# Cross attention with a routed feed-forward: routing by batch, per-row notes, and two tiles ahead of the plan

## The chip, the cores and the metric

The kernel runs on one core of one Trainium2 chip. The metric is the device time of one launch in microseconds (us), lower is better. Three runs of the kernel before took 859.74, 860.9 and 861.03 us (median 860.9).

## The reference

```python
x = x + xattn(layernorm(x), ctx, mask)          # x, ctx: 4 x 512 x 512; the mask keeps some of 512 context rows
x = x + ffn(layernorm(x), router_weight, w_in, w_out, bias)
# ffn, with T = 2048 tokens and 8 experts:
logits = tokens @ router_weight.T
top_vals, top_idx = top_k(logits, 2); gates = softmax(top_vals)
for each expert e:
    a, b = split(tokens @ w_in[e].T); o = (silu(a) * b) @ w_out[e].T
    acc += gate[:, e] * o                        # the gate is 0 where e is not one of the token's two
out = acc + bias
```

Each token visits two of eight experts, so the feed-forward has 4096 rows of work. Worked out from the reference's inputs, the eight experts get 557, 582, 342, 411, 801, 614, 495 and 294 of them; rounded up to tiles of 128 rows this is 5+5+3+4+7+5+4+3 = 36 tiles. Expert 0 gets 133 rows of batch 0 and 144 of batch 1.

## The kernel before

Every product of fp32 matrices is made of three passes of fp32r matmuls (high by high, high by low, low by high). So each operand is split into a rounded part and a rest: ScalarE (ACT) writes the rounded part, VectorE (DVE) or GpSimd (POOL) the rest.

**Attention.** The 2048 tokens are 16 tiles of 128 rows (n = 0..15, four per batch b). TensorE (PE) works through 16 slots; slot n transposes the normalised rows of tile n+1 (`rows_turn`), makes the scores of tile n, transposes the probabilities of tile n-1 and makes the read-out of tile n-2 (`read`, L518-529). DVE adds each read-out to the residual (`residual`, L956-971). In slot 3 of a batch the second norm's rows of the batch before are transposed and multiplied with the router (`rows2_turn`, `logits`, L531-543). The first norm is applied by DVE (`normalise`), the second by ACT (`normalise2`); the inverse root goes over ACT's Sqrt table and five DVE steps (`root`, `root_out`). SyncE (SP) stores the normalised rows to a DRAM table `xn_rows`. POOL adds the bias to the residual and stores it as the base of the output.

**Routing.** After the last logits, one block of DVE code (L1067-1155) picks the two experts of all 2048 tokens at once, ranks the rows within each expert (three PE matmuls), turns the ranks into slots, builds one-hot tables, and PE sums 32 matmuls (L606) into a list of which token and which gate belongs to each of up to 42 x 128 slots. It ends with a plan for the engines: each tile's expert, whether it changes, whether it is in use. Each engine then waits on `plan_ready`.

**Feed-forward.** A device loop over tiles t (L461, L668, L870, L1217); a tile that isn't in use is skipped. For a tile, POOL gathers 128 rows by an indirect DMA (`gather`, L409-413), PE transposes them (`x_turn`), makes four chunks of the first product (`up`, 12 matmuls each, L617-629), transposes each gated chunk (`g_turn`) and makes four chunks of the second (`down`, 6 matmuls each, L636-647). DVE scales the sum by the gate (`y_out`, L1184-1188) and POOL adds it to the output with an accumulating indirect DMA (L458). `up` of chunk 0 of tile t+1 runs inside tile t. Where the expert changes, ACT, DVE and POOL split the new weights; where it does not, they copy one number into a `sink` tile so that the semaphore counts stay equal.

The order of the work on each engine is written out by hand; each engine has its own in-order queue and semaphores tie them together.

## Time and profile before

| | us |
|---|---|
| median of three runs | 860.9 |
| profiled execution, span from first to last instruction | 860.2 |
| PE busy | 802.8 (93%) |
| DVE / ACT / POOL busy | 396.0 / 318.6 / 323.7 |
| matmuls of `up` (1740) and `down` (864) | 430.4 / 222.4 |

The page also cuts the span in 40 slices of 21.5 us, one digit (tenths) each:

```
PE   5899999349999999999999999999999999999993
DVE  4786774995222723263452272222362227226321
PEclk9999999759999999999999999999999999999997
```

PE is nearly full in all slices but the first, the last and the eighth and ninth (150 to 193 us), where DVE is at its fullest and TensorE's granted clock falls. Left of the gap is the attention, right of it the feed-forward. A PE that is busy here is one with a matmul in its array; the ends of matmuls are modelled.

### The profile page before, as it was taken

How to read it: one execution, taken by the hardware profiler on the slowest of the kernel's cores; microseconds unless marked ns; L12 is line 12 of the kernel's file. 1: busy time of each engine (PE TensorE's matmuls, PEld its weight loads, DVE VectorE, ACT ScalarE, POOL GpSimd, SP SyncE). 2: the span in 40 equal slices, each digit the busy share in tenths (PEclk: the TensorE clock that was granted, in tenths of full speed). 3: DMA queues.
4: the chain of work that ended last, by engine and by line, in shares of the span. 5: the costliest groups of instructions: out<-in, count | busy, mean ns of one | idle time of the engine just before them, and what ended most of it. 6: DMA issues, size and time to landing. Idle time of an engine off the chain costs nothing.

```text
span 860.2 us, 17726 instructions
## 1 busy us (share of the span) xinstructions
PE 802.8 (93%) x3892; PEld 659.5 (77%) x3893; DVE 396.0 (46%) x826; ACT 318.6 (37%) x780; POOL 323.7 (38%) x371
## 2 busy tenths in 40 slices
PE   5899999349999999999999999999999999999993
PEld 5778788248888888888888888888888888888882
DVE  4786774995222723263452272222362227226321
ACT  3555647203222622262352262222352226226321
POOL 4335253724112551246272254112173126414621
PEclk9999999759999999999999999999999999999997
DMA  8523453403611281119145128111136122811211
GB/s 279 182 90 131 156 214 123 171 0 106 250 24 24 72 286 32 24 24 329 24 178 176 26 85 279 24 24 28 33 134 219 24 32 92 267 24 24 36 25 24
DMA packets 28512, 92.48 MB, mean 108 GB/s; under 512 B 3344, under 2 KB 3344, under 8 KB 24400
## 3 DMA queue, kind: packets, MB, share of 16 engines
q1 hardware_dynamic: 19104, 68.44, 21.6%
q0 software_dynamic: 9392, 23.86, 13.1%
q8 instruction: 6, 0.10, 0.0%
q14 instruction: 10, 0.08, 0.0%
HBM read 262.95 MB, written 18.09 MB: 327 GB/s over the span
## 4 chain that ended last, share of the span: by engine, by line
PE 85%; DVE 6%; issue 2%; POOL 1%; ACT 0%; DVEq 0%; ACTq 0%; POOLq 0%
PE bank L626 46%; PE bank L644 23%; PE bank L484 7%; PE bank L526 4%; PE bank L509 3%; PE bank L541 1%; DVE work L1070 1%; POOL wout L422 1%; DVE bn L890 0%; DVE resid L964 0%; PE bank L606 0%; DVE bn L968 0%; DVE probs L1152 0%; DVE rows L925 0%; DVE wout L1113 0%
## 5 line engine op out<-in xcount | busy, mean ns | idle before, releaser
L626 PE MATMUL bank<-win,rowsT 128*128 128x512 f32 x1740 | 430.4, 397 | 0.9 <-DVE rowsT L1170 0.9
L626 PEld LDWEIGHTS bank<-win,rowsT 128*128 128x128 f32 x1740 | 318.5, 188 | 64.2 <-DVE rowsT L1170 1.1
L644 PE MATMUL bank<-wout,gT 128*128 128x512 f32 x864 | 222.4, 399 | 0.0
L1176 DVE TENSOR_TENSOR work<-bank,work 128x256 f32<-128x256 f32 x145 | 61.3, 423 | 282.4 <-ACT work L826 277.3
L644 PEld LDWEIGHTS bank<-wout,gT 128*128 128x128 f32 x864 | 154.1, 188 | 33.1 <-DVE gT L1180 6.0
L826 ACT ACTIVATE work<-bank 128x256 f32<-128x256 f32 x145 | 56.0, 386 | 321.1 <-PE bank L626 321.1
L407 POOL COPY sink_pool<-ones 128x1 f32<-128x1 f32 x119 | 21.9, 188 | 284.7 <-ACT sink_act L811 280.8
L396 POOL TENSOR_TENSOR wout<-raw_out,wout 128x1024 fp32r<-128x1024 f32 x30 | 94.0, 3150 | 33.3 <-ACT wout L756 28.4
L1180 DVE TENSOR_TENSOR gT<-bank,gT 128x256 fp32r<-128x256 f32 x144 | 60.0, 417 | 60.4 <-ACT gT L831 60.4
L1162 DVE TENSOR_TENSOR win<-raw_in,win 128x2048 fp32r<-128x2048 f32 x28 | 72.7, 2596 | 22.7 <-ACT win L756 22.7
L831 ACT ACTIVATE gT<-bank 128x256 fp32r<-128x256 f32 x144 | 54.9, 381 | 71.5 <-PE bank L484 71.5
L458 POOL DMA_INDIRECT out<-probs,idx_to x36 | 57.4, 1595 | 55.1 <-DVE probs L1188 48.8
L352 POOL TENSOR_TENSOR win<-raw_in,win 128x512 f32 (+1 forms) x30 | 39.3, 1336 | 62.6 <-ACT win L685 62.5
L756 ACT ACTIVATE win<-raw_in 128x2048 fp32r<-128x2048 f32 x32 | 61.3, 1916 | 3.0 <-issue 3.0
L484 PE MATMUL bank<-ident,work 128*128 128x128 f32 x288 | 54.7, 271 | 0.0
L484 PEld LDWEIGHTS bank<-ident,work 128*128 128x128 f32 x288 | 40.0, 139 | 18.8
L412 POOL DMA_INDIRECT rows<-xn_rows,idx x38 | 38.3, 1009 | 33.1 <-POOL idx L447 30.8
L526 PE MATMUL bank<-win,wout 128*128 128x512 f32 (+1 forms) x192 | 49.7, 409 | 0.1
L811 ACT COPY sink_act<-ones 128x1 f32<-128x1 f32 x239 | 38.8, 190 | 26.3 <-issue 23.6
L509 PE MATMUL bank<-win,rowsT 128*128 128x512 f32 (+1 forms) x192 | 47.6, 397 | 0.0
L484 PE MATMUL bank<-ident,rows 128*128 128x128 f32 x220 | 33.9, 277 | 9.7 <-DVE rows L925 4.6
L509 PEld LDWEIGHTS bank<-win,rowsT 128*128 128x128 f32 x192 | 36.9, 192 | 7.8
(149 smaller groups left out, 632.2 us busy)
## 6 DMA issues: line engine op xcount, KB each, us to landing
raw_in<-w_in SPq DMA_DIRECT2D x152, 1024.0 KB
raw_out<-w_out SPq DMA_DIRECT2D x152, 512.0 KB
raw_in<-ctx_cols SPq DMA_DIRECT2D x4, 1024.0 KB, 5.4
raw_in<-ctx_rows SPq DMA_DIRECT2D x4, 1024.0 KB, 6.3
out<-resid POOLq DMA_DIRECT2D x4, 1024.0 KB, 5.1
xn_rows<-raw_out SPq DMA_DIRECT2D x14, 256.0 KB, 2.1
resid<-x SPq DMA_DIRECT2D x1, 2048.0 KB, 11.5
resid<-x SPq DMA_DIRECT2D x2, 512.0 KB, 3.8
```

Source lines behind the costliest of these rows:

```text
L396: return pool.tensor_tensor(wout[:, LO, c, :], raw_out[:, c, :], wout[:, HI, c, :], ALU.subtract)
L458: pool.indirect_dma_start(out, bass.IndirectOffsetOnAxis(idx_to[:], 0), probs[:, 0, :], None, compute_op=ALU.add).then_inc(y_added, 16)
L484: mm = pe.transpose(dst[:, k * P:(k + 1) * P], src[:, k * P:(k + 1) * P], ident[:])
L509: mm = pe.matmul(b_scores[j % 2][:], rowsT[j % 2][:, s, k, :], ctx_part(par, 0, v, k), start=False, stop=(m == 3 * KD))
L526: mm = pe.matmul(b_read[:], probsT[j % 2][:, s, k, :], ctx_part(par, 1, v, k), start=(m == 0), stop=(m == 3 * KM - 1))
L626: mm = pe.matmul(b_h[c][:], rowsT[0][:, s, k, :], win[:, v, c, k * CF:(k + 1) * CF], start=(m == 0), stop=(m == 3 * KD - 1))
L644: mm = pe.matmul(b_y[:], gT[c % 2][:, s, k, :], wout[:, v, c, k * D:(k + 1) * D], start=(c == 0 and m == 0), stop=(c == CHUNKS - 1 and m = ...
L756: return act.activation(dst[:, HI, c, :], raw[:, c, :], ACT.Copy)
L826: act.activation(silus[c % 2], b_h[c][:, 0:CG], ACT.Silu).then_inc(silu_done, 1)
L1162: dve.tensor_tensor(win[:, LO, c, :], raw_in[:, c, :], win[:, HI, c, :], ALU.subtract).then_inc(win_ready[c], 1)
L1176: dve.tensor_tensor(gated[c % 2], b_h[c][:, CG:CF], silus[c % 2], ALU.mult).then_inc(g_done, 1)
L1180: dve.tensor_tensor(gT[c % 2][:, LO, :, :].rearrange("p k q -> p (k q)"), b_gT[c % 2][:, 0:CG], gT[c % 2][:, HI, :, :].rearrange("p k q -> ...
```

## The change

1. **Routing by batch.** The block over 2048 tokens becomes functions over one batch of 512 (`route_first`, `route_second`, `route_count`, `route_gates`, `route_slots`). Those of batches 0 and 1 run on DVE inside the attention slots of batches 2 and 3. Those of batches 2 and 3 are laid between the steps of the last slots and of the first tile.
2. **Scattered notes.** The one-hot tables and the 32 matmuls go. DVE computes the place of each (token, expert) pair, and POOL writes a note of 12 bytes (token, gate, target row) to it with indirect DMAs into a DRAM table: 8 DMAs of 128 notes per batch (`scatter`, new L365-371), 32 in all. SP then reads the table back.
3. **Two lead tiles.** Tiles 0 and 1 always belong to expert 0 and hold its first 256 rows out of batches 0 and 1. Their notes are read as soon as batches 0 and 1 are scattered. Tile 0 is then laid out step by step between the last attention steps and the routing of batches 2 and 3, ahead of the plan. Tile 1 runs behind the plan, and tiles from 2 on in the device loop. Expert 0 keeps 301 rows for its tiles in the loop, which is 3 tiles, so that 2 + 34 = 36 tiles are run as before (worked out from the same counts).
4. **Root by Ln and Exp.** ACT loads one table set that holds both and computes exp(-0.5 ln v); DVE's part is four steps in place of six. The first norm's `normalise` moves from DVE to ACT.
5. **One word per tile.** The plan is one packed integer per tile; each engine loads it once and takes the fields out with shifts. Splits and semaphores count experts and not tiles, so that the `sink` copies go.
6. **Bias.** It is added to the product on DVE (`y_out` has two instructions) and no longer to the residual on POOL; SP stores the output's base.
7. The attention's loops are unrolled.

The core of the diff:

```diff
 POOL
+            def scatter(b):
+                pool.wait_ge(routed, b + 1)
+                pool.wait_ge(blank_in, 16)
+                for j in range(TB):
+                    for c in range(TOP_K):
+                        pool.indirect_dma_start(notes_dram, bass.IndirectOffsetOnAxis(places_i[:, b, c, j:j + 1], 0),
+                                                to_note[:, TB * b + j, c, :], None).then_inc(scattered[b], 16)
...
+            scatter(1)
...
+            pool.wait_ge(lead_in, 16)
+            for b in range(2):
+                pool.wait_ge(xn_stored[b], 32)
+            pool.wait_ge(rowsT_done, TT + 1)
+            gather_lead(0)
...
+            first_wout_lo(2)
+            pool.wait_ge(gathered, 16)
+            gather_lead(1)
+            first_wout_lo(3)
+            first_wout_lo(0)
+            first_wout_lo(1)
+            scatter(2)
+            scatter(3)
 SP
+            sp.wait_ge(scattered[0], 16 * TOP_K * TB)
+            sp.wait_ge(scattered[1], 16 * TOP_K * TB)
+            sp.dma_start(lead_notes[:], notes_all[:, 0:LEAD, :]).then_inc(lead_in, 16)
...
+            sp.wait_ge(scattered[2], 16 * TOP_K * TB)
+            sp.wait_ge(scattered[3], 16 * TOP_K * TB)
+            sp.dma_start(notes[:], notes_all).then_inc(notes_in, 16)
 PE, behind slot 15
+            probs_turn(TT - 1)
+            read(TT - 2)
+            rows2_turn(B - 2, 2)
+            rows2_turn(B - 2, 3)
+            x_turn(0)
+            logits(B - 2, 2)
+            logits(B - 2, 3)
+            read(TT - 1)
+            rows2_turn(B - 1, 0)
+            rows2_turn(B - 1, 1)
+            up(0, 0, 0)
+            logits(B - 1, 0)
+            logits(B - 1, 1)
+            up(0, 1, 0)
+            rank(B - 2)
...
+            up(1, 0, 0)
+            down(0, 3, 0)
+            pe.wait_ge(plan_ready, 1)
+            tile(1, word_at_tile(pe, 1), late=True)
 ACT
-                act.activation(ve[:, 1, cols], ve[:, 0, cols], ACT.Sqrt).then_inc(rs_sqrt, 1)
+                act.activation(ve[:, 1, cols], ve[:, 0, cols], ACT.Ln).then_inc(rs_log, 1)
+                act.wait_ge(rs_log, r + 1)
+                act.activation(ve[:, 2, cols], ve[:, 1, cols], ACT.Exp, scale=-0.5).then_inc(rs_guess, 1)
 DVE
-                dve.tensor_scalar(probs[:, 0, :], b_y[:], col(gate_of, t), None, ALU.mult).then_inc(y_copied, 1)
+                dve.tensor_tensor(probs[:, 0, :], b_y[:], bias_bc, ALU.add).then_inc(y_copied, 1)
...
+                dve.tensor_scalar(probs[:, 1, :], probs[:, 0, :], gate, None, ALU.mult).then_inc(y_scaled, 1)
```

The order on the engines, at the places that the prediction speaks of. PE, from the last read-out of the attention (source tile `wout`) to the first `up`; before:

```order
L526 MATMUL bank<-win,wout 128x512 x11
L541 MATMUL bank<-router,raw_out 128x8 [waits rows2T_copied]
...
L598 MATMUL bank<-work,not_earlier 128x128 [waits chosen]
L599 MATMUL bank<-work,ones 128x128
L600 MATMUL bank<-work,ones 128x8
L606 MATMUL bank<-wout 128x126 [waits token_hot,onehots]
L606 MATMUL bank<-wout 128x126 x15
...
L484 MATMUL bank<-ident,rows 128x128 [waits xT_ready,gathered]
...
L626 MATMUL bank<-win,rowsT 128x512 [waits g_done,win_ready0,xT_ready]
```

And now, from the last read-out but one (L544 is `read`, L504 a transpose, L563 `logits`, L625 `up`):

```order
L544 MATMUL bank<-win,wout 128x512 x11
L504 MATMUL bank<-ident,resid 128x128 [waits rows2T_copied,rows2_ready]
...
L504 MATMUL bank<-ident,rows 128x128 [waits rowsT_lo,xT_ready,gathered]
L504 MATMUL bank<-ident,rows 128x128 x3
L563 MATMUL bank<-router,work 128x8 [waits rank_taken,rows2T_copied]
...
L544 MATMUL bank<-win,wout 128x512 [waits resid_done,probsT_lo,ctx_ready1]
...
L625 MATMUL bank<-win,rowsT 128x512 [waits g_done,win_ready0,xT_ready]
L625 MATMUL bank<-win,rowsT 128x512 x11
```

The transposes of the first gathered rows (`bank<-ident,rows ... gathered`) stood behind the whole routing and now stand ahead of the last read-out of the attention; the 32 matmuls of L606 are gone.

POOL, from the weights' first rests to the first tile; before:

```order
L392 TENSOR_TENSOR win<-raw_in,win 128x2048 [waits win_hi2,read_done]
L392 TENSOR_TENSOR win<-raw_in,win 128x2048 [waits win_hi3]
L422 TENSOR_TENSOR wout<-work,marks 128x16x42 [waits tile_found] x2
L429 COPY idx<-token_of 128x1 [waits y_added,out_based,tokens_ready,xn_stored1,xn_stored0]
L412 DMA rows<-xn_rows,idx 128x512 [waits idx_ready]
L396 TENSOR_TENSOR wout<-raw_out,wout 128x1024 [waits wout_hi0]
```

And now, from the notes of batch 1 to the first tile's rows by the plan:

```order
L370 DMA notes<-to_note,places_i 18432x3 [waits blank_in,routed]
L370 DMA notes<-to_note,places_i 18432x3 x7
L424 DMA rows<-xn_rows,lead_notes 128x512 [waits rowsT_done,xn_stored1,xT_done,xn_stored0,lead_in]
L406 TENSOR_TENSOR wout<-raw_out,wout 128x1024 [waits wout_hi2]
L424 DMA rows<-xn_rows,lead_notes 128x512 [waits xT_done,gathered]
L406 TENSOR_TENSOR wout<-raw_out,wout 128x1024 [waits wout_hi3]
...
L370 DMA notes<-to_note,places_i 18432x3 [waits blank_in,routed]
L370 DMA notes<-to_note,places_i 18432x3 x7
...
L414 TENSOR_LOAD plan [waits xn_stored2,xn_stored3,notes_in,plan_ready]
```

Eight indirect DMAs of batch 1 now stand ahead of the first gather, and sixteen more (batches 2 and 3) ahead of the first gather by the plan.

DVE, the end of the first tile and the plan (L1203 and L1199 are steps of tile 0 and 1, L1209 and L1218 the two steps of `y_out`), now:

```order
L1203 TENSOR_TENSOR gT<-bank,gT 128x256 [waits gT_hi]
L1096 TENSOR_TENSOR rest<-totals,lead_count 128x8 [waits rows2_ready,out_based2]
...
L1199 TENSOR_TENSOR work<-bank,work 128x256 [waits gT_done,silu_done,route]
...
L1209 TENSOR_TENSOR probs<-bank,resid 128x512 [waits y_part,lead_in,route,bias_in]
L1218 TENSOR_SCALAR probs<-probs,lead_notes 128x512 [waits y_added,y_copied]
L1115 MEMSET resid 128x1
...
L1137 TENSOR_SCALAR in_use<-ends 1x1 [waits route]
```

Sixteen steps of `plan_out` (L1115 to L1137) stand behind tile 0's output, and with them the signal `plan_ready` on which PE waits.

## Rows read from the trace of the kernel before

**Rows 1.** Windows: stretch, length, PE, PEld, DVE, ACT, POOL busy, PEclk, DMA, GB/s.
```profile
17.00:158.00 141.00, 134.16 (x731) 111.91 (x729) 100.67 (x233) 82.85 (x141) 58.66 (x47) 0.98 0.42 149
158.30:201.60 43.30, 15.60 (x80) 14.99 (x81) 39.02 (x63) 7.34 (x13) 22.99 (x12) 0.57 0.23 79
222.33:846.70 624.37, 624.37 (x2941) 508.35 (x2939) 237.59 (x490) 216.88 (x595) 227.50 (x280) 1.00 0.32 93
```

**Rows 2.** The chain of waits through the gap: start us, us, what.
```profile
162.46 8.92 DVE work L1070
...
195.56 2.99 DVE probs L1152
...
201.60 5.74 PE bank L626 x24
```

**Rows 3.** Timeline, start of the second tile: start us, us, engine line op.
```profile
222.33 2.88 PE L626 MATMUL bank<-win,rowsT 128*128 128x512 f32 x12
```

**Rows 4.** Timeline, PE and DVE in the last attention slots.
```profile
129.76 2.89 PE L509 MATMUL bank<-win,rowsT 128*128 128x512 f32 x12
129.80 0.75 DVE L964 SCALAR_TENSOR_TENSOR resid<-bank,smax,resid 128x512 f32<-128x512 f32 x1 [1.05 <-PE bank L526]
...
133.79 1.93 PE L541 MATMUL bank<-router,raw_out 128*128 128x8 f32 x16
...
146.30 1.03 PE L484 MATMUL bank<-ident,raw_out 128*128 128x128 f32 x8
...
147.47 2.96 PE L526 MATMUL bank<-win,wout 128*128 128x512 f32 x12
```

**Rows 5.** Timeline, DVE: a normalise step, small routing steps, a weight split.
```profile
34.33 0.55 DVE L925 TENSOR_SCALAR rows<-resid,mvs,rstd 128x512 f32<-128x512 f32 x1 [0.15 <-DVEq L921]
...
174.25 0.18 DVE L1088 CAST marks<-gates 128x32 fp32r<-128x32 f32 x1
174.47 0.19 DVE L1089 TENSOR_TENSOR marks<-gates,marks 128x32 fp32r<-128x32 f32 x1
...
190.01 0.45 DVE L1131 TENSOR_REDUCE probs<-rows 1x42 f32<-1x294 f32 x1
...
371.19 2.29 DVE L1162 TENSOR_TENSOR win<-raw_in,win 128x2048 fp32r<-128x2048 f32 x1 [1.87 <-ACT win L756]
```

**Rows 6.** Groups by line: busy us, mean ns of one, idle before.
```profile
L1188 DVE TENSOR_SCALAR probs<-bank,gate_of 128x512 f32<-128x512 f32 x36 | 27.0, 749 | 30.2 <-PE bank L644 17.1 <-DMA out<-probs,idx_to 13.1
L1180 DVE TENSOR_TENSOR gT<-bank,gT 128x256 fp32r<-128x256 f32 x144 | 60.0, 417 | 60.4 <-ACT gT L831 60.4
L412 POOL DMA_INDIRECT rows<-xn_rows,idx x38 | 38.3, 1009 | 33.1 <-POOL idx L447 30.8 <-DVE in_use L1155 1.3 <-POOL idx L429 0.9
L681 ACT ACT_TABLE_LOAD x5 | 6.4, 1283 | 0.1
```

**Rows 7.** DMA issues: KB each, median us from issue to landing.
```profile
xn_rows<-raw_out SPq DMA_DIRECT2D x14, 256.0 KB, 2.1
rows<-xn_rows,idx POOLq DMA_INDIRECT x38, 3.4
out<-probs,idx_to POOLq DMA_INDIRECT x36, 4.9
```

**Rows 8.** Timeline, POOL: a gather behind a short copy.
```profile
356.19 1.00 POOL L412 DMA_INDIRECT rows<-xn_rows,idx  x1 [0.85 <-POOL idx L447]
```

**Rows 9.** Timeline, POOL beside DVE in the gap.
```profile
162.26 8.95 POOL L392 TENSOR_TENSOR win<-raw_in,win 128x2048 fp32r<-128x2048 f32 x2
...
196.12 2.36 POOL L396 TENSOR_TENSOR wout<-raw_out,wout 128x1024 fp32r<-128x1024 f32 x1
```

**Rows 10.** Timeline, PE's filler matmuls at the end of the gap.
```profile
193.21 4.84 PE L490 MATMUL bank<-ones 128*128 128x128 f32 x24
...
198.99 1.73 PE L490 MATMUL bank<-ones 128*128 128x128 f32 x14
```

**Rows 11.** Timeline, the kernel's last instruction on an engine.
```profile
848.94 1.59 POOL L458 DMA_INDIRECT out<-probs,idx_to  x1 [1.74 <-DVE probs L1188]
```

More of the change, by code:

```diff
@@ L30 @@
 CHUNKS = 4
+LEAD = 2
 LN_EPS = 1e-5
@@ L555, in slot @@
                     rows2_turn(b - 1, 1)
-                if not (first and j == 0):
-                    probs_turn(n - 1, j - 1)
+                if n >= 2:
+                    read(n - 2)
                 if second:
@@ L561, in slot @@
                     logits(b - 1, 1)
-                if not (first and j < 2):
-                    read(n - 2, b - 1 if j < 2 else b, j - 2)
-                if second:
+                if second and b < B - 1:
                     rows2_turn(b - 1, 2)
@@ L647, in down, with tile @@
                 mm.then_inc(y_part, 1)
-            def tile(t):
-                up(t, 1)
+            def tile(t, word, late=False):
+                e = expert_in(pe, word)
+                next_e = pe.snap(e + next_changed_in(pe, word))
+                up(t, 1, e)
                 g_turn(t, 0)
-                up(t, 2)
+                up(t, 2, e)
                 g_turn(t, 1)
-                down(t, 0)
-                x_turn(t + 1)
-                up(t, 3)
+                down(t, 0, e)
+                if not late:
+                    x_turn(t + 1)
+                up(t, 3, e)
@@ new lines, in _ @@
+            rank(B - 2)
+            g_turn(0, 0)
+            rows2_turn(B - 1, 2)
+            rows2_turn(B - 1, 3)
+            up(0, 2, 0)
+            logits(B - 1, 2)
+            logits(B - 1, 3)
+            g_turn(0, 1)
+            pe.wait_ge(rank_taken, B - 1)
+            down(0, 0, 0)
+            up(0, 3, 0)
+            rank(B - 1)
+            g_turn(0, 2)
+            down(0, 1, 0)
+            x_turn(1)
+            down(0, 2, 0)
+            g_turn(0, 3)
+            up(1, 0, 0)
@@ new lines, in tile @@
+                silu(t + 1, 0)
+                win_split(3, t + 1, next_e, next_changed)
+                wout_split(1, t + 1, next_e, next_changed)
+                wout_split(2, t + 1, next_e, next_changed)
+                act.sem_inc(order, 1)
+            act.wait_ge(plan_ready, 1)
+            tile(1, word_at_tile(act, 1), late=True)
+            with act.Fori(LEAD, LEAD + SLOT_TILES) as t:
+                word = word_at_tile(act, t)
+                with act.If(live_in(act, word) != 0):
+                    tile(t, word)
@@ L1216, in _ @@
-            product(0, 0)
-            with dve.Fori(0, SLOT_TILES) as t:
-                live = dve.snap(dve.value_load(plan[0:1, 3, bass.ds(t, 1)], min_val=0, max_val=1))
-                with dve.If(live != 0):
-                    tile(t)
+                y_out(t, None if late else word)
+                win_lo(3, next_e, next_changed)
+                dve.sem_inc(order, 1)
+            dve.wait_ge(consts, 3)
+            dve.wait_ge(x_in[0], 16)
+            stats1(0, (0, 1))
+            dve.wait_ge(x_in[1], 16)
@@ new lines, in _ @@
+            dve.wait_ge(mv2_done, TT - 2)
+            root_in(B + 1, EARLY)
+            probs_lo(TT - 1)
+            first_win_lo(0)
+            root_out(B + 1, EARLY)
+            residual(TT - 2)
+            x_lo(0)
+            route_first(B - 2)
+            route_second(B - 2)
+            residual(TT - 1)
+            dve.wait_ge(mv2_done, TT)
+            root_in(B + 2, LATE)
+            route_count(B - 2)
+            first_win_lo(1)
+            root_out(B + 2, LATE)
+            product(0, 0)
@@ new lines, in _ @@
+            product(1, 0)
+            plan_tiles()
+            dve.wait_ge(bias_in, 16)
+            dve.wait_ge(lead_in, 16)
+            y_out(0)
+            plan_out()
+            dve.wait_ge(plan_ready, 1)
+            dve.wait_ge(notes_in, 16)
+            tile(1, word_at_tile(dve, 1), late=True)
+            with dve.Fori(LEAD, LEAD + SLOT_TILES) as t:
+                word = word_at_tile(dve, t)
+                with dve.If(live_in(dve, word) != 0):
+                    tile(t, word)
```

1207 lines of the change are left out of this document (625 added, 582 removed).

## The prediction

> **What bounds the kernel now.** I read the busy shares first, then the busy time by stretch, the chain of waits through the odd stretch, and last the timeline there. By stretch [rows 1] there are three kernels in one. From 222.33 to 846.70 PE is busy for all of 624.37 us: 35 tiles of 17.84 us, and the line of `up` has hardly any idle time. From 17 to 158 (attention) PE is busy 134.16 of 141 us. Between them, from the last logits at 158.3 to the first `up` at 201.6, PE works 15.6 of 43.3 us, much of it filler, and DVE 39.0. The chain [rows 2] runs there through DVE's routing, PE's sum of one-hot tables and again DVE. So a gain can come out of this gap, at most 7 us out of the attention (its idle time), and next to none out of the tile loop: `sink` copies, fewer loads of the plan and ACT's table loads lie beside a PE that has no gap there. The number of tiles stays 36, by the counts of the reference's inputs.
>
> **The yardstick.** What follows the first `up` of tile 1's chunk 1 is the same work in both kernels. It starts at 222.33 [rows 3]. So I look for the time at which it will start now.
>
> **PE's own work does not set it.** Slot 15's scores end at 129.76 + 2.89 = 132.65 [rows 4]. Twelve matmuls take 2.8 us of it (their first overlaps), eight transposes 1.0, two logits 1.9 [rows 4], six matmuls half of twelve. From there to the transposes of the first gathered rows: 0.6 + 1.0 + 2.8 + 1.9 + 0.6 + 2.8 + 1.0 = 10.7, so PE asks for the rows at 143.4. Behind them up to the last `down` of tile 0 I add the steps in the order of the listing and get 34 us: without a wait PE would be through at 178.
>
> **The first gather comes late (chain 1).** The read-out of tile 12 reaches DVE at 129.80 [rows 4]; with its two statistics DVE is through at 131.7. Twelve small steps (three of gates, nine of slots) follow. A small step costs 0.2 us from start to start (174.25 to 174.47) [rows 5]: 2.4, so the places of batch 1 are known at 134.1. Now POOL: eight indirect DMAs. The trace has none back to back. One is 1.0 us of POOL's time [rows 6], and 0.85 us idle stands ahead of it where it waited for a copy [rows 8]. So the step from one to the next is between 1.0 and 1.9 us; I take 1.3, near the lower end, since no copy stands between them. With 0.7 of start, the last is issued at 134.1 + 0.7 + 7 x 1.3 = 143.9. Landing takes 3.4 (gather) to 4.9 (accumulate) [rows 7]; these writes are small but share the engines with weights: 4.2, so 148.1. SP reads the lead notes back: 0.3 + 2.1 [rows 7] = 150.5. POOL's gather: 0.85 + 3.4 [rows 7, 8] = 154.8. PE therefore waits 154.8 - 143.4 = 11.4 us at `x_turn(0)`, with the last read-out, six logits and all of batch 3's second norm queued behind it.
>
> **DVE's list sets the end (chain 2).** DVE starts `x_lo(0)` at 154.8 + 0.6 (transposes) + 0.8 (ACT) = 156.2. From there to `plan_ready` it has: 88 small steps (55 of routing two batches, 5 of the root, 25 of the plan, 3 of the residual) x 0.2 = 17.6; four steps over 287 to 336 elements x 0.47 = 1.9; three weight rests x 2.29 = 6.9 [rows 5]; five products and four rests of g x 0.42 = 3.8 [rows 6]; two x rests 1.4; the residual's two large steps 1.45; `y_out` 0.75 [rows 6] + 0.55 (the second one, from SBUF to SBUF, as an unhindered normalise [rows 5]). Sum 34.4. To this come waits: for the last read-out about 1, for tile 0's last `g_turn`, `up` and `down` about 2, for ACT's Silu and its table (1.28 a load [rows 6]) and the ranks about 1.5: 4.5. And POOL: in the gap a DVE step with both operands in SBUF stood still until POOL's large subtraction ended (L1070 took 8.9 us beside two of 8.95 together; L1152, over 42 elements, took 3.0 and ended with L396) [rows 2, 9]. Four such subtractions (2.4 us each) now stand beside this list; half the DVE's time is on PSUM operands or waits, and one hit of 2.4 is what I add. Sum 34.4 + 4.5 + 2.5 = 41.4, so `plan_ready` at 197.6, and 0.9 later (load of the word) PE starts tile 1: 198.5. In that wait of about 10 us TensorE's clock goes to its lower level, as it is in the gap (0.57 of full as a mean, 1.2 GHz for most of it) [rows 1]. In the trace 24 filler matmuls took 4.84 us there and 14 took 1.73 after, 0.20 against 0.12 each [rows 10]: about 2 us are lost. So tile 1 starts, in effect, at 200.5. Gain: 222.3 - 200.5 = 21.8.
>
> **The notes of batches 2 and 3 stay just covered (chain 3).** Batch 2's places are known some 17.5 us of DVE's list behind the start of `x_lo(0)`; with s us per scatter, sixteen in a row, 4.2 for landing and 2.4 for SP's read, the notes are in SBUF at 172 + 23 s (7 s of it from chain 1): 201.9 at s = 1.3. DVE waits for them ahead of tile 1's second product, and PE misses that product 6.4 us behind its start, at 204.9. Three us of slack; gather and transposes of tile 2 come later still.
>
> **The rest.** The end: the last chain (DVE's scaling, 1.6 of POOL, 4.9 to landing) [rows 7, 11] gets one more DVE step, 0.55, and two more unused tiles to skip: +1.0, between 0.6 and 2. Tile 1's late transposes: +0.3. Attention: sixteen normalise steps, each at least 0.55, go from DVE (100.7 of 141 us busy) to ACT (82.9; it loses the root's table loads, five of 1.28, and those that switch back) [rows 1, 5, 6]; DVE gets about 12 us of routing in eight slots and ACT a wait for DVE's gates inside two of them. PE idles 6.8 us there; I take -1.0, between -4 and +3. Unrolling: nothing. The tile loop: PE takes about six more register steps per tile, ahead of an `up` for which 18 matmuls (4.2 us) are still queued: nothing, at most 0.1 x 34 = 3.4 us.
>
> Sum against the profiled execution: 860.2 - 21.8 + 1.0 + 0.3 - 1.0 = 838.7. The median is 0.7 above that span: **839.5 us**.
>
> **Rivals.**
> - **A, the scatters cost nearly 1.9 us each.** For it: the 0.85 idle ahead of a gather. Then the first gather is 4.2 us later (PE would start at 202.7), and the notes come at 172 + 23 x 1.9 = 215.7; PE has to wait for the product until 216.1, not 209.1. In effect 211.7, gain 10.6: **850.5**. Against it: nothing else lies between two scatters.
> The Trainium skill (DMA: Bandwidth & Descriptors, "Anatomy of one DMA — SWDGE (gpsimd) path") gives each DMA of this kind a fixed cost of about 2.0 us. If it were paid on POOL one after the other, s would be 2.0 and the time an estimated 853; the row for POOL shows 1.0 us of work and 3.4 to landing, so that part of the cost overlaps, and no run here yet shows eight in a row.
> - **B, everything early.** Scatters of 1.0 us that land in 3.4, an attention 3 us shorter, DVE's waits filled: `x_lo(0)` starts at 150.3, the plan is there at 186.7, gain 33.7: **828**. Against it: the list has several hand-overs between three engines.
> - **C, the other side: the scatters go one at a time.** If POOL holds each until it has landed (3.4, as a gather takes), the notes come at 172 + 78 = 250 and tile 1 starts, in effect, at 246: 24 us later than before, **884**. The line of notes_in crosses the old start at 172 + 23 s - 4 = 222.3, so it turns slower from s = 2.4 us on. Against it: all 38 gathers let go of POOL after 1.0 us, well ahead of their landing.
> - **D, the change does not do what it says**: tile 0 is laid into the gap but PE waits as long as before, since DVE's 41 us are as long as the 39 before. It is why the gain is 22 and not 43. It would be whole only if the list began where the gap began; it begins earlier, by the reordering, so I give no loss for it by itself (within 0.2% only by chance).
>
> **Chances.** The forecast's case (832 to 846) 0.60; A 0.14; B 0.19; C 0.05; within 0.2% of before (which is what a measurement of this kernel can tell from no change, about 1.7 us) 0.02. Faster 0.93, same 0.02, slower 0.05. The range takes in B and A but for their outer ends: 828 to 852.
>
> **What would show it.** (1) PE idle at `x_turn(0)` of about 11 us, released by the gather; if under 4, chain 1 is wrong. (2) Scatters 1.3 us apart. (3) `plan_ready` (the last plan step on DVE) near 198, with DVE over 80% busy from 156 on, and a second PE gap of about 10 us ahead of tile 1. (4) notes_in 3 us ahead of its need. (5) 36 accumulating DMAs, 17.84 us a tile, no idle on `up`. (6) One or two table sets in the attention in place of ten loads. The prediction fails as a whole if PE's first gap is absent (chain 2 then begins earlier) or if PE waits inside tile 1 for the notes.

## The result and the profile after

The changed kernel takes 883.1 us (median of 4 runs, 881.5 to 885.4), the kernel before beside it 861.0 (4 runs). The ratio is 1.025, with a 95% interval of 1.023 to 1.028: 2.5% slower, where 839.5 us was forecast. The profiled execution has a span of 879.8 us, 19.6 more than the one before; it was the fastest of the four, so the medians are 22.1 apart.

Busy time by stretch, of the kernel after: attention, from the last attention work to the start of `up` chunk 1 of tile 1, and the tile loop (columns as in [rows 1]).

```profile
17.00:150.00 133.00, 126.52 (x637) 106.08 (x636) 89.19 (x246) 72.66 (x138) 50.43 (x59) 0.92 0.46 166
151.70:210.31 58.61, 39.04 (x189) 33.12 (x189) 38.14 (x118) 19.85 (x33) 30.84 (x24) 0.79 0.43 158
210.31:864.00 653.69, 634.63 (x2940) 513.29 (x2940) 255.64 (x413) 192.92 (x371) 195.99 (x171) 0.99 0.30 87
```

The gap is filled, as the change says: PE works 39.0 us in it where it had 15.6 [rows 1]. But the third row was a PE without any idle time, and now 19.1 us of it are idle. The waits of PE say for what (line, releaser: us in all, times, longest), kernel after:

```profile
PE bank L504 <- DVE work L1199: 17.4, 7, 2.5
PE bank L504 <- DMA rows<-xn_rows,lead_notes: 9.0, 1, 9.0
PE bank L625 <- issue: 8.0, 1, 8.0
...
PE bank L504 <- ACT rows L739: 5.6, 3, 2.8
PE bank L625 <- DVE win L1178: 2.0, 1, 2.0
PE bank L563 <- DVE tables L1075: 2.0, 1, 2.0
```

The first line was not there before: seven waits of 2.5 us, one at each change of expert, in the transposes of a gated chunk, for DVE's `product` (L1199). The weight load of these transposes (PEld) needs the product first, and its waits are the full delay:

```profile
PEld bank L504 <- DVE work L1199: 20.3, 7, 2.9
```

Where the 19.6 us come from, by marks that both traces have:

| stretch | before | after | after - before | forecast |
|---|---|---|---|---|
| start to `up` chunk 1 of tile 1 | 222.33 | 210.31 | -12.0 | -24.8 |
| from there to the transposes for tile 3 | 25.2 | 27.3 | +2.1 | +2.3 |
| from there to the last tile's transposes | 588.8 | 614.5 | +25.7 | 0 |
| from there to the end of the span | 23.9 | 27.7 | +3.8 | +1.0 |

Nearly all tiles without a change of expert take 17.8 to 17.9 us in both (after, two that follow a change take 18.0 and 19.0), and before, the tiles with a change take no more. After, the seven tiles with one take 20.8 to 22.0.

### The profile page after: what moved, and what is told of

It reads as the page before. It is cut to its first block, busy times and chain, and to the rows that moved or that the text cites. A ratio compares the mean times of both kernels' runs of the same rounds, so it can differ in the third digit from the quotient of the medians.

```text
span 879.8 us, 15336 instructions
## 1 busy us (share of the span) xinstructions
PE 811.7 (92%) x3824; PEld 663.3 (75%) x3825; DVE 392.0 (45%) x798; ACT 294.3 (33%) x557; POOL 288.4 (33%) x271
## 4 chain that ended last, share of the span: by engine, by line
PE 79%; issue 8%; DVE 5%; POOL 2%; DMA 2%; DVEq 1%; ACT 1%; SPq 0%; POOLq 0%; ACTq 0%
PE bank L625 41%; PE bank L643 23%; PE bank L504 7%; PE bank L527 3%; PE bank L544 3%; POOL notes L370 2%; PE bank L563 1%; DMA raw_in<-ctx_cols 1%; DVE work L1199 1%; DVE probs L1209 1%; POOL win L362 0%; DVE win L1178 0%; PE bank L509 0%; DMA rows<-xn_rows,lead_notes 0%; DVE resid L1012 0%
## 5 line engine op out<-in xcount | busy, mean ns | idle before, releaser
L625 PE MATMUL bank<-win,rowsT 128*128 128x512 f32 x1740 | 434.7, 400 | 10.0 <-issue 8.0
L625 PEld LDWEIGHTS bank<-win,rowsT 128*128 128x128 f32 x1740 | 321.9, 190 | 74.7 <-issue 8.4
L1199 DVE TENSOR_TENSOR work<-bank,work 128x256 f32<-128x256 f32 x145 | 61.3, 423 | 289.2 <-ACT work L861 288.4
L462 POOL DMA_INDIRECT out<-probs,both_idx x36 | 57.8, 1605 | 251.4 <-DVE probs L1218 243.9
L406 POOL TENSOR_TENSOR wout<-raw_out,wout 128x1024 fp32r<-128x1024 f32 x32 | 101.8, 3198 | 66.2 <-ACT wout L781 66.2
L1178 DVE TENSOR_TENSOR win<-raw_in,win 128x2048 fp32r<-128x2048 f32 x32 | 88.6, 2769 | 24.8 <-ACT win L781 24.8
L1203 DVE TENSOR_TENSOR gT<-bank,gT 128x256 fp32r<-128x256 f32 x144 | 60.2, 418 | 63.9 <-ACT gT L866 63.8
L411 POOL DMA_INDIRECT rows<-xn_rows,both_idx x36 | 36.4, 1010 | 117.6 <-PE bank L504 110.0
L504 PE MATMUL bank<-ident,work 128*128 128x128 f32 x288 | 55.9, 276 | 17.4 <-DVE work L1199 17.4
L504 PEld LDWEIGHTS bank<-ident,work 128*128 128x128 f32 x288 | 39.8, 141 | 37.8 <-DVE work L1199 20.3
L362 POOL TENSOR_TENSOR win<-raw_in,win 128x512 fp32r<-128x512 f32 x30 | 39.3, 1331 | 71.3 <-ACT win L723 71.3
L527 PE MATMUL bank<-win,rowsT 128*128 128x512 f32 x192 | 51.9, 424 | 0.0
L544 PE MATMUL bank<-win,wout 128*128 128x512 f32 x192 | 50.0, 410 | 0.0
L504 PE MATMUL bank<-ident,rows 128*128 128x128 f32 x212 | 35.0, 291 | 14.6 <-DMA rows<-xn_rows,lead_notes 9.0
L527 PEld LDWEIGHTS bank<-win,rowsT 128*128 128x128 f32 x192 | 40.2, 210 | 9.0
L504 PEld LDWEIGHTS bank<-ident,rows 128*128 128x128 f32 x212 | 28.6, 153 | 21.9 <-DMA rows<-xn_rows,lead_notes 9.3
L370 POOL DMA_INDIRECT notes<-to_note,places_i x32 | 33.8, 1056 | 27.0 <-DVE places_i L1083 18.0
```

What stands on the lines that cost most here:

```text
L406: return pool.tensor_tensor(wout[:, LO, c, :], raw_out[:, c, :], wout[:, HI, c, :], ALU.subtract)
L462: pool.indirect_dma_start(out, bass.IndirectOffsetOnAxis(idx_to, 0), probs[:, 1, :], None, compute_op=ALU.add).then_inc(y_added, 16)
L504: mm = pe.transpose(dst[:, k * P:(k + 1) * P], src[:, k * P:(k + 1) * P], ident[:])
L527: mm = pe.matmul(b_scores[j % 2][:], rowsT[j % 2][:, s, k, :], ctx_part(b % 2, 0, v, k), start=False, stop=(m == 3 * KD))
L544: mm = pe.matmul(b_read[:], probsT[j % 2][:, s, k, :], ctx_part(b % 2, 1, v, k), start=(m == 0), stop=(m == 3 * KM - 1))
L625: mm = pe.matmul(b_h[c][:], rowsT[0][:, s, k, :], win[:, v, c, k * CF:(k + 1) * CF], start=(m == 0), stop=(m == 3 * KD - 1))
```

## One change of expert, before and after

At a change, ACT makes the high parts of the new weights, DVE the rests of w_in (L1162 before, L1178 after), POOL those of w_out (L396, L406). Timeline of the kernel before: DVE, POOL, and PE's transposes that need the product.

```profile
383.85 0.74 DVE L1188 TENSOR_SCALAR probs<-bank,gate_of 128x512 f32<-128x512 f32 x1
384.51 3.52 DVE L1162 TENSOR_TENSOR win<-raw_in,win 128x2048 fp32r<-128x2048 f32 x1
387.95 0.41 DVE L1176 TENSOR_TENSOR work<-bank,work 128x256 f32<-128x256 f32 x1
...
382.30 10.35 POOL L396 TENSOR_TENSOR wout<-raw_out,wout 128x1024 fp32r<-128x1024 f32 x3 [4.05 <-ACT wout L756]
...
388.47 0.37 PEld L484 LDWEIGHTS bank<-ident,work 128*128 128x128 f32 x2
388.70 0.38 PE L484 MATMUL bank<-ident,work 128*128 128x128 f32 x2
```

The middle one of POOL's three rests, by itself:

```profile
385.84 4.45 POOL L396 TENSOR_TENSOR wout<-raw_out,wout 128x1024 fp32r<-128x1024 f32 x1
```

POOL's three rests stand back to back and last 3.57, 4.45 and 2.40 us. DVE's last rest is issued while the first runs and takes 3.52 in place of 2.29 [rows 5]: it stood still until POOL's first ended, at 385.9. POOL's second then ended 2.3 us behind DVE's rest, about the time that a rest of POOL takes alone (2.4 [rows 9]): the two engines take turns. The product comes at 387.95 and is done at 388.36; PE's weight load for its transposes begins at 388.47, without a wait. The slack of the tile loop at this place was 0.1 us.

The same place in the kernel after, at its first change:

```profile
285.10 0.68 DVE L1209 TENSOR_TENSOR probs<-bank,resid 128x512 f32<-128x512 f32 x1
286.09 1.32 DVE L1218 TENSOR_SCALAR probs<-probs,notes_sb 128x512 f32<-128x512 f32 x1 [0.31 <-DVE probs L1209]
287.33 4.49 DVE L1178 TENSOR_TENSOR win<-raw_in,win 128x2048 fp32r<-128x2048 f32 x1
291.75 0.41 DVE L1199 TENSOR_TENSOR work<-bank,work 128x256 f32<-128x256 f32 x1
...
283.53 10.52 POOL L406 TENSOR_TENSOR wout<-raw_out,wout 128x1024 fp32r<-128x1024 f32 x3 [7.74 <-ACT wout L781]
...
292.21 0.69 PE L504 MATMUL bank<-ident,work 128*128 128x128 f32 x2 [2.49 <-DVE work L1199]
```

The second step of `y_out`, SBUF to SBUF, is issued beside POOL's first rest and lasts 1.32 us; at the end of the kernel, with POOL idle, the same step takes 0.49. It ends 0.3 us behind POOL's first rest (3.59 us, until 287.12). DVE's weight rest is so issued 0.3 us after POOL's second has begun (287.07), waits that one out too, and takes 4.49. The product is 2.9 us later, against PE's `up`, than before. All seven changes have these times within 0.1 us.

What follows differs from one change to the next. At four of the seven PE's granted clock falls behind the wait: above, the two transposes take 0.69 us in place of 0.38. At the other three it stays at its upper level behind the same wait:

```profile
385.43 0.44 PE L504 MATMUL bank<-ident,work 128*128 128x128 f32 x2 [2.48 <-DVE work L1199]
```

These three tiles take 2.9 us more than 17.84; the four others, with the tile behind them, 4.1 to 4.5. Of the 25.7 us, the late product so makes 20.3 and the clock 5.4. The experiments had to show that the second step does it, and in which way.

The Trainium skill (SBUF — State Buffer, "Who interferes with whom") has VectorE and GpSimd share one pair of ports, held for a whole instruction by whichever came first: a two-input step from SBUF contends with a GpSimd step that reads SBUF, and a `tensor_scalar` from SBUF to SBUF can contend too, whereas a step with one SBUF input outside the two-port modes does not. The two timelines agree with it: 3.52 and 4.49 for 2.29, 1.32 for 0.49, POOL's 4.45 for 2.40, and no lengthening of the steps that read a PSUM bank (0.68, 0.74).

## Experiments on the tile loop

**Run 1, one step.** In the changed kernel:

```
-  dve.tensor_tensor(probs[:, 0, :], b_y[:], bias_bc, ALU.add)
...
-  dve.wait_ge(y_copied, t + 2)
...
-  dve.tensor_scalar(probs[:, 1, :], probs[:, 0, :], gate, None, ALU.mult)
+  dve.tensor_scalar(probs[:, 1, :], b_y[:], gate, None, ALU.mult)
```

> The changed kernel, but y_out is one step again: gate times the PSUM bank into SBUF. The bias is left out of the result. Theory (shared access): at each of the 7 expert changes the second step of y_out, which reads and writes SBUF, waits out GpSimd's running weight rest (1.32 us in place of 0.49), takes the gap behind it, and DVE's last weight rest then waits out GpSimd's next one too; PE idles 2.5 us and comes back at a lower clock, 25 us in all behind 7 changes. Without the step: tiles at a change 18.0 us like the others, time 856 to 862. Rival (plan words): the delay is the decoding of the packed word on DVE's sequencer; the time then stays above 878. Rival (arrival of weights or notes): no change, 883.

Measured: 859.0 us (ratio to before 0.997, interval 0.995 to 0.999), 24.1 less than the changed kernel. The tiles at a change take 18.2 us, and PE's matmuls have no idle time there. The kernel leaves the bias out. So the loss of the loop hangs on `y_out`; plan words, weights and notes are as they were, and both rivals fall as its cause.

**Run 2, two steps, both on PSUM.**

```
-  dve.tensor_tensor(probs[:, 0, :], b_y[:], bias_bc, ALU.add)
+  dve.tensor_tensor(b_y[:], b_y[:], bias_bc, ALU.add)
...
-  dve.tensor_scalar(probs[:, 1, :], probs[:, 0, :], gate, None, ALU.mult)
+  dve.tensor_scalar(probs[:, 1, :], b_y[:], gate, None, ALU.mult)
```

> The changed kernel, but the first step of y_out adds the bias within the PSUM bank, and the second goes from PSUM to SBUF: two steps and one wait as before, neither of them from SBUF to SBUF. Theory (shared access): neither step waits for GpSimd, DVE's last weight rest is ready before GpSimd's first rest ends, as with one step: 856 to 864. Rival (length): it is the one step more with its wait, about 1 us of DVE, that makes the rest late; then the loss stays, 878 to 885.

Measured: 860.0 us (0.997, 0.995 to 0.999). Timeline of its first change of expert:

```profile
286.67 0.69 DVE L1210 TENSOR_TENSOR bank<-bank,resid 128x512 f32<-128x512 f32 x1
287.68 0.75 DVE L1219 TENSOR_SCALAR probs<-bank,notes_sb 128x512 f32<-128x512 f32 x1 [0.31 <-DVE bank L1210]
288.35 2.49 DVE L1179 TENSOR_TENSOR win<-raw_in,win 128x2048 fp32r<-128x2048 f32 x1
290.76 0.41 DVE L1200 TENSOR_TENSOR work<-bank,work 128x256 f32<-128x256 f32 x1
...
285.11 10.34 POOL L407 TENSOR_TENSOR wout<-raw_out,wout 128x1024 fp32r<-128x1024 f32 x3 [7.75 <-ACT wout L782]
```

The same two steps and the same wait of 0.31 between them, beside the same POOL rest: now 0.75, and the weight rest catches the end of POOL's first one and takes 2.49. The granted clock is full through the whole tile loop. It is the place of the operand and not the length of the list. The bias is kept; this is the repair.

**Run 3, the order.** DVE's last weight rest stands ahead of `y_out` in the changed kernel.

> The changed kernel, but DVE's last weight rest stands ahead of y_out. Theory (shared access): the rest takes the first gap between GpSimd's rests, but then the second step of y_out waits for the next one (until 7.5 us behind the start of the three), and the product behind it is still late, by about 1.8 us in place of 2.5 at each change: 876 to 881. Rival (it is the order of the rest alone, which stands behind y_out): the loss goes, 856 to 862.

Measured: 882.4 us (1.025, 1.021 to 1.028), no gain at all. DVE's timeline at the first change:

```profile
283.72 3.69 DVE L1178 TENSOR_TENSOR win<-raw_in,win 128x2048 fp32r<-128x2048 f32 x1 [0.39 <-ACT win L781]
287.34 0.68 DVE L1209 TENSOR_TENSOR probs<-bank,resid 128x512 f32<-128x512 f32 x1
288.33 1.59 DVE L1218 TENSOR_SCALAR probs<-probs,notes_sb 128x512 f32<-128x512 f32 x1 [0.31 <-DVE probs L1209]
289.83 0.41 DVE L1199 TENSOR_TENSOR work<-bank,work 128x256 f32<-128x256 f32 x1
```

The rest takes the first gap (3.69), then the scaling waits for POOL's second rest (1.59), and the product is late as before: PE idles 2.4 us, not the 1.8 I expected. In either order DVE's two steps wait out one rest of POOL's each; only which step waits for which rest changes. The size was off, because PE asks for the product at 287.9, earlier than I had read.

**Run 4, the reverse.** In the kernel before, `y_out` is split in two steps through SBUF.

> The kernel before, but y_out is two steps with a wait between: PSUM to SBUF, then gate times that into SBUF. Theory (shared access): the loss of the changed kernel appears in the kernel before: 2.5 us of PE's idle time and a lower clock at each of 7 changes, 878 to 888. Rival (length): one step more costs DVE about 1 us, of which most lies beside PE, 861 to 868. Rival (plan words): nothing, 861.

Measured: 887.0 us (1.031, 1.026 to 1.035), 25.0 us more than the kernel before beside it (862.0). The loss appears in a kernel that has nothing else of the change.

Here DVE's timeline at its first change, and PE's wait:

```profile
292.72 1.40 DVE L1192 TENSOR_SCALAR probs<-probs,gate_of 128x512 f32<-128x512 f32 x1 [0.23 <-issue]
294.04 4.48 DVE L1163 TENSOR_TENSOR win<-raw_in,win 128x2048 fp32r<-128x2048 f32 x1
```
```profile
PE bank L485 <- DVE work L1177: 14.7, 7, 2.1
```

The product is done 2.5 us later than before at each of the seven changes, 17.8 us in all. The tile loop is 25.3 us longer than before; the other 7.5 are the clock, which falls behind five of the seven.

With runs 1, 2 and 4 the loop's loss is shown from both sides. A small remainder is left in run 2, whose tiles at a change take 18.2 us, 0.4 more than the others, seven times. PE's weight load still waits there:

```profile
PEld bank L505 <- DVE work L1200: 2.5, 7, 0.4
```

DVE's last weight rest but one ends 0.4 us later against PE's `up` than before, and POOL's first rest, which waits that one out, and DVE's last, which waits out POOL's, are as much later. 0.25 of this 0.4 stands on ScalarE, which begins its rounding of the weights that much later behind its copy of g. What delays it was not tested; the fields of the plan word remain a candidate for this small part.

## Experiments on the part ahead of the loop

With `y_out` on PSUM tile 1 starts 10.5 us earlier than before, and the later stretches give 8.6 of it back (2.2 in the first tiles, 2.3 at the changes, 4.1 at the end). What held the front? PE's timeline of the kernel after, in slots 8, 11 and 12 of the attention:

```profile
72.39 4.91 PE L527 MATMUL bank<-win,rowsT 128*128 128x512 f32 x12
...
97.13 1.11 PE L504 MATMUL bank<-ident,rows 128*128 128x128 f32 x4 [2.81 <-ACT rows L739]
...
108.47 1.92 PE L563 MATMUL bank<-router,work 128*128 128x8 f32 x16 [2.03 <-DVE tables L1075]
...
111.57 3.58 PE L563 MATMUL bank<-router,work 128*128 128x8 f32 x16
...
116.32 5.12 PE L527 MATMUL bank<-win,rowsT 128*128 128x512 f32 x12
```

Twelve matmuls of `scores` take 2.9 us at full clock [rows 4] and 5.12 here; sixteen of `logits` 1.93 [rows 4] and 3.58. These two low stretches stand behind a wait. Up to slot 7 the changed kernel is 4.7 us ahead of the one before (58.50 against 63.16); at slot 15 it is 8.8 behind (138.34 against 129.53). Of the 13.5 us between, 2.7 are lost in slot 10, whose end is the first wait, 5.0 in slot 11, 2.4 in slot 12 and 2.2 in slot 8. In slot 8 the scores take 4.91 us, ahead of both waits; the longest wait just ahead of them is 0.25 us. That part has another cause, which stays open. The first wait goes back to ScalarE:

```profile
92.31 0.21 ACT L777 ACTIVATE small<-small 128x4 f32<-128x4 f32 x1 [3.31 <-DVE small L1051]
```

The gates' Exp waits 3.3 us there for VectorE's choice, with the context's split, the rows' copy and the root queued behind it. The second is `logits` of batch 1, which share a bank with the ranks of batch 0 and wait until `route_slots(0)` has read them; that step stood behind a residual.

The next runs start from run 2. Since the first loads land up to 3.3 us apart from run to run, starts are counted from the first `scores` of slot 0: tile 1 at 205.0 before, 193.8 after, 194.6 in run 2. A single trace is not exact to a microsecond: run 9 below has the same front as run 2 and starts tile 1 at 193.7, since slot 11 took 20.8 us in the trace of run 2 and 17.8 in that of run 9. The gains below are counted from run 2 and are 0.8 us less counted from run 9; the medians of runs 5, 6 and 8 are 2.7 to 2.9 us below that of run 2. The intervals of these runs still overlap with that of run 2; it is run 10, with all three, that is clear of it.

**Run 5, the gates' Exp a slot later.**

```
-  if b >= 2 and j == 1: gate_exps(b - 2)     # behind exps
+  if b >= 2 and j == 2: gate_exps(b - 2)     # behind normalise
```

> The version with both steps of y_out on PSUM, and ScalarE's gate_exps of batches 0 and 1 stands one slot later, behind probs_hi and normalise instead of ahead of rows_hi. In the trace of the changed kernel ScalarE waited 3.3 us there for VectorE's choice of batch 0, its split of the context and rows_hi came behind, and PE waited 2.81 us for rows(12) and then ran 12 matmuls in 3.9 to 5.0 us. Theory: that wait goes and with it 3.5 to 4.5 us of the attention; from there on everything is earlier by as much: 855 to 857. Rival (the rest of the head covers it: the lead tiles' notes or the weights are what is late): slot 11 begins 3.5 us earlier, but tile 1 at the same time: 860.

Measured: 857.2 us (0.995, 0.993 to 0.997). The wait of 2.8 is 1.27, tile 1 starts at 190.6, 4.0 earlier. The head does follow the attention, as the theory said; the time is at the upper edge of what it gave.

**Run 6, ranks read ahead of the residual.** `route_slots(0)` moves from the end of VectorE's slot to ahead of `residual(n - 2)`.

> The version with both steps of y_out on PSUM, and VectorE's route_slots(0) stands ahead of residual(9) in slot 11. In the trace of the changed kernel PE's logits of batch 1 waited 2.03 us for it (it stood behind a residual that needs read(9)), and the slot took 17.85 us where the kernel before had 12.84. Theory: the wait goes, the clock's fall behind it in part: 2 to 4 us earlier from slot 12 on, time 856 to 858. Rival (the low clock comes of the order of small matmuls, not of the wait): the 2 us only, and the 16 logits still at over 3 us: 858.

Measured: 857.0 us (0.995, 0.993 to 0.997); no wait of 2 us, slot 11 takes 14.25 where it took 17.85 in the changed kernel, tile 1 at 190.2, 4.4 earlier. The clock still falls further on: the `scores` of slot 12 take 5.07 for 2.93. So the wait was worth its 2 us and a part of the low clock behind it.

**Run 7, and PE's old order of the small pieces** (the order of the calls, in short).

```
+  rows2_turn 0, 1; probs_turn; logits 0, 1; read
-  probs_turn; rows2_turn 0, 1; read; logits 0, 1
```

> As the one with route_slots(0) earlier, and PE's order in the slots that hold a second part of a batch is that of the kernel before again: two rows2 transposes, probs_turn, two logits, read, two transposes, two logits, so that ScalarE's copies lie beside a read. Theory: PE has no waits of 0.3 to 0.5 us between the small pieces, the clock stays full through slots 7, 8, 11 and 12: 2.2 us at slot 8, some 4 to 5 at slots 11 and 12, besides the 2 of the wait: 851 to 854. Rival (the clock falls of its own there): as without the order, 856 to 858.

Measured: 858.7 us (0.996, 0.993 to 0.998), tile 1 at 191.3, 1.1 later than in run 6. A miss: neither the 851 to 854 of the theory nor quite the 856 to 858 of its rival. Timeline of PE:

```profile
108.43 1.95 PE L564 MATMUL bank<-router,work 128*128 128x8 f32 x16 [1.87 <-ACT work L774]
110.24 4.58 PE L545 MATMUL bank<-win,wout 128*128 128x512 f32 x12
...
118.46 2.93 PE L528 MATMUL bank<-win,rowsT 128*128 128x512 f32 x12
```

The `scores` of slot 12 are back at 2.93, but a new wait of 1.87 for ScalarE's copy stands ahead of the logits, and the read-out behind them runs at the lower clock (4.58). Slots 7 and 8 do the same: the scores of slot 8 are back at 2.93, but slot 7 takes 16.1 us in place of 13.5. The order moves the loss from one piece to another; it takes none away.

**Run 8, fillers.** 44 and 40 matmuls into a bank that is free, ahead of `x_turn(0)` and of the wait for the plan.

> The version with both steps of y_out on PSUM, with 44 filler matmuls of 128 columns in PE's wait for the first lead tile's rows (7.5 to 9 us) and 40 in its wait for the plan (8.0 us). Theory: PE runs the pieces behind the first wait at full clock, 5 to 6 us earlier at the end of tile 0, but the plan is not ready earlier by more than 1 to 2 us, since VectorE's list takes 46 us from the lead rows on; the second fillers save the 1.4 us that tile 1's first 12 matmuls lose: 856 to 858. Rival (the clock is what the front loses): 853 to 855.

Measured: 857.2 us (0.995, 0.992 to 0.997), tile 1 at 191.4, 3.2 earlier, and its first 12 matmuls take 2.99 in place of 4.35. The pieces behind the first wait came 3.5 us faster (5 to 6 expected), but VectorE's list still took 43.5 us (45.7 in run 2), so 2.2 us came through to the plan. Slot 15 was 1.1 us earlier than in run 2 already, ahead of the fillers, so that part of the 3.2 is not theirs. Behind the start of tile 1 its first matmuls save 1.4.

**Run 9, no iterations without work.** Every engine's tile loop ends at tile 36.

> The version with both steps of y_out on PSUM, and the tile loop of every engine ends at tile 36, where the tiles in use end for these inputs, so that no iteration without work follows (the changed kernel has 5 of them, the kernel before 3). Theory: behind the last add SyncE waited 8.9 us for PE's sequencer in the changed kernel and 5.9 us in the kernel before, and these are the iterations without work at 1.5 us each; without them the wait is 0 to 1.5 us and the end 7 to 8.9 us earlier: 851 to 853. Rival (the end is fixed: the last transfer and the engines' leaving the block): 859 to 860.

Measured: 856.1 us (0.994, 0.992 to 0.996), 3.8 less than run 2. SyncE's last wait, for PE's sequencer, in the kernels before, after and in this run:

```profile
SPq L57 <- PEq L57: 5.9, 1, 5.9
```
```profile
SPq L51 <- PEq L51: 8.9, 1, 8.9
```
```profile
SPq L51 <- PEq L51: 4.2, 1, 4.2
```

The mechanism is right and its size was not: five iterations without work cost 4.7 us of that wait, 0.94 each, and 4.2 remain with none. I had put down all of it to them. From the last tile's transposes to the end of the span it is 27.9 us in run 2 and 23.1 here. So of the end's +3.8, 3.0 are in this wait; two iterations more than before explain 1.9 of that, and the other 1.1 stays open. The loop ends at 36 for these inputs alone, so this is a measurement and not a kernel for any input.

**Run 10, runs 2, 5, 6 and 8 together** (42 and 36 fillers).

> Both steps of y_out on PSUM, gate_exps one slot later, route_slots(0) ahead of residual(9), 42 and 36 fillers in PE's two waits. Counted from the first scores of slot 0, tile 1 began at 193.8 us in the changed kernel, at 194.6 with y_out on PSUM alone, and 4.0, 4.4 and 3.2 us earlier with each of the other three. Theory: they lie one behind the other on the path and add up to 10 to 12 us: tile 1 at 183 to 185 from slot 0, time 848 to 850. Rival (they share a wait: the clock's fall behind slot 11 is what the first two save both): 5 to 7 us, 853 to 855.

Measured: 850.6 us (0.987, 0.985 to 0.989); tile 1 starts at 184.3, 10.3 earlier than in run 2, of a sum of 11.6. By medians it is 9.4 us, where the three alone sum to 8.4. So the parts lie one behind the other on the path, and the rival falls; the time is 0.6 above what the theory gave. It keeps everything the changed kernel computes, and beats both: by 1.3% the kernel before.

**Run 11, lead rows without the notes.**

```
-  IndirectOffsetOnAxis(lead_notes[:, t, TOKEN:TOKEN + 1], 0)
+  IndirectOffsetOnAxis(to_note[:, t, 0, TOKEN:TOKEN + 1], 0)
```

POOL's wait for the lead notes is gone too, and `scatter(1)`, eight DMAs, stands behind the first gather and not ahead of it. The lead tiles work on other rows than they should, so this is a measurement and no repair.

> The version with both steps of y_out on PSUM, but the rows of the two lead tiles are gathered by the token numbers of the first two tiles, which lie in SBUF, and not by the notes that come back from DRAM; scatter(1) stands behind the first of these gathers. The lead tiles so get other rows than the reference has them in. Theory: PE's wait of 7.5 to 9 us for the first lead rows goes, VectorE's list to the plan begins 6 to 9 us earlier and takes as long as before, so tile 1 begins 6 to 8 us earlier: 852 to 854. Rival (the weights of expert 0 or VectorE's older work hold the list): the wait goes, tile 1 comes 0 to 2 us earlier, 858 to 860.

Measured: 849.7 us (0.986, 0.983 to 0.989), 10.3 less than run 2 and more than the 6 to 8 expected. PE asks for the rows and has them:

```profile
156.06 0.60 PE L504 MATMUL bank<-ident,rows 128*128 128x128 f32 x4
```

Tile 1 starts at 186.0, 8.6 earlier (7.7 against run 9). This is the price of the way through DRAM, from the eight scatters of batch 1 to the notes read back: the wait for the rows was 7.5 us in run 2 and 8.8 in run 9, so it is on the path in full.

**Run 12, run 10 without the iterations that do no work.**

> All four edits of the 850.6 us version, and the tile loop ends at tile 36 on every engine. Theory: the iterations without work lie behind everything else, so their 3.8 to 4.7 us come off in full: 846 to 847. Rival (with the tiles earlier, something else, the last transfer or SyncE's own checks, sets the end): 849 to 851.

Measured: 843.4 us (0.978, 0.975 to 0.980); SyncE's wait is 4.0. From the last tile's transposes to the end it is 23.1 us in place of 28.0: 4.9 us, as between runs 2 and 9, so the iterations do come off in full. The profiled spans differ by 4.6 (850.0 and 845.4); the medians differ by 7.2, more than expected and more than the end explains, with runs of each version spread over 3 to 5 us. The other 2.3 us stay open.

## Why the prediction was wrong

The prediction had 839.5 us, the kernel takes 883.1. Two of its steps failed, and a term of chain 2 was mis-sized.

- **"The tile loop: nothing, at most 3.4"** is the one that turned the sign. It counted PE's register steps and looked nowhere at what DVE does beside POOL at a change of expert. The prediction did use the collision, with a step of 8.9 us as its proof [rows 2, 9], but only in the gap, and it took the second step of `y_out` at 0.55, unhindered, once, for the end. There was a row that spoke: a weight rest takes 2.29 alone [rows 5], and at a change 3.52, so the last one already stood behind POOL, with 0.1 us to spare. Measured +25.7, 20.3 of it the late product and 5.4 the clock. Runs 1, 2 and 4 show the second step of `y_out` as the cause of all but 2.3 us.
- **"Attention -1.0, between -4 and +3"**: slot 15 came 8.8 us later than before, outside its range. The busy shares by stretch gave room on ACT and DVE (both fell), and a share can't show that ACT waits in order inside a slot. Two waits of 2 to 3 us and the lower clock behind them make most of it, and runs 5 and 6 gave back 4.0 and 4.4 (3.1 and 3.5 against run 9); 2.2 us at slot 8 have another cause, which stays open. "ACT a wait for DVE's gates inside two of them" was named there and costed at nothing.

The other steps, with what they measured:

- **Chain 1** was right in kind. Twelve small steps ended at 142.6 and not 134.1 (attention's delay). Scatters follow at 1.26 us (1.3 forecast), so rival A (1.9) falls. Landing took 2.1, not 4.2. PE waited 9.0 us (11.4), and DVE began `x_lo(0)` at 162.5 (156.2).

```profile
145.42 0.95 POOL L370 DMA_INDIRECT notes<-to_note,places_i  x1 [0.30 <-issue]
146.68 0.96 POOL L370 DMA_INDIRECT notes<-to_note,places_i  x1 [0.30 <-issue]
...
160.69 1.11 PE L504 MATMUL bank<-ident,rows 128*128 128x128 f32 x4 [9.02 <-DMA rows<-xn_rows,lead_notes]
```

The Trainium skill (DMA: Bandwidth & Descriptors, "Anatomy of one DMA — SWDGE (gpsimd) path") gives such a DMA a fixed cost of about 2.0 us. The 2.1 us from issue to landing agree with it. The rows show that it is not paid eight times on POOL: 1.26 us from one to the next.

- **Chain 2** set the start of tile 1, as forecast, but the list took 46.5 us in place of 41.4:

```profile
162.47:208.97 46.50, 37.25 (x180) 31.30 (x180) 35.80 (x110) 18.20 (x29) 25.81 (x20) 0.83 0.51 193
```

```profile
166.92 2.16 DVE L1037 TENSOR_TENSOR tables<-tables,small 128x32 f32<-128x32 f32 x1
...
172.56 2.23 DVE L1062 TENSOR_TENSOR upto<-upto 128x32 f32<-128x32 f32 x1
```

  DVE is busy 35.8 us of it, 4.0 of which are these two small steps that stood behind a weight rest of POOL (0.19 alone). So the work proper is 31.8 (34.4 forecast), the collisions 4.0 (2.5) and the idle time 10.7 (4.5): the waits are the term that was mis-sized. PE at its lower clock is one cause (run 8 took 2.2 off). The collisions are another: the second one pushes DVE's weight rest to 174.72, PE's `up` waits 2.0 us for it and then takes 5.49 for its twelve matmuls, and DVE waits 2.2 for that chunk.
- **The sum of the front**: forecast -24.8 (the -1.0 of the attention in it), measured -12.0. Of the 12.8, 7.3 lie ahead of `x_lo(0)`, 5.1 in the list, 0.4 behind it.
- **Chain 3** held: the notes of all batches were asked for at 209.3, the gather of tile 2 went at 214.1, and PE did not wait for it.
- **The end**: +3.8 where 1.0 (0.6 to 2) was taken. The second step of `y_out` has its 0.5; the iterations without work were under-sized, and 1.1 stays open.
- **Rival C** gave 884 by scatters that go one at a time. The number came out by chance and the mechanism did not: they go at 1.26 us.

Of the signs, the first two, the fourth and the count of 36 adds came in; the third came 11 us late, with DVE at 77%; the fifth, "no idle on `up`", held for `up` itself, while the seven waits stood on the transposes beside it; the sixth came in, with one table load at the start of the attention and none in its slots (four in the whole kernel, 13 before).

## What to carry to other kernels

Ahead of a change that adds a step on one of two engines that get in each other's way, find the place where both are busy and the slack is least, which here was not the place the change was about, and compare the duration of the same instruction there and elsewhere: 3.52 beside 2.29 was in the trace of before. An operand that could stay in PSUM kept a step out of the collision, for 0.26 us more of that step (0.75 for 0.49). And a wait put into an in-order queue is priced by what stands behind it on that engine, plus what PE loses in clock when it idles: behind the same wait at the seven changes, nothing at three and 1.2 to 1.6 us at four.

## What the runs showed of the hardware

- **A lost gap costs a whole instruction of the other engine.** A DVE step that was issued 0.3 us after POOL's second subtraction had begun waited 2.2 us for it. The same two steps and wait in `y_out`, with one operand in SBUF and not in PSUM, made the tile loop 23.4 us longer (614.5 against 591.1 in run 2), 3.3 per change of expert.
- **A scatter of POOL's also stands behind DVE's large subtraction.** Alone it takes 0.96 us. The two of this kernel that were issued beside one took 1.95 and 2.79 and ended 0.83 and 0.86 us behind DVE's end. The second:

```profile
185.90 2.29 DVE L1178 TENSOR_TENSOR win<-raw_in,win 128x2048 fp32r<-128x2048 f32 x1
...
186.26 2.79 POOL L370 DMA_INDIRECT notes<-to_note,places_i  x1 [3.23 <-DVE places_i L1083]
```

- **PE's clock after short waits.** Behind seven waits of 2.5 us that look alike, each after a long stretch of `up` and `down` at full clock, the granted clock fell four times and stayed up three times (two transposes in 0.69 or in 0.44 us). In run 2, where the wait was 0.4, it stayed up all seven times. In the attention it was 0.92 after and 0.98 before [rows 1], with 6.5 and 6.8 us of idle PE in the two stretches.
